# The context's keys, placed values and mask rows of the last layer's attention, made in an earlier layer

**Profiler page.** One profiled execution on the slowest core, in us unless ns is written; L12 is line 12 of the kernel. 1 busy time (PEld: TensorE's weight loads), 2 busy tenths in 40 slices (PEclk: granted clock), 3 DMA queues, 4 the chain that ended last, 5 costly groups with the idle time before them and its releaser, 6 DMA issues. The chain is left out here.

```text
span 889.8 us, 11028 instructions; the slowest of 8 cores (884.3 to 889.8 us)
## 1 busy us (share of the span) xinstructions
PE 676.5 (76%) x3732; PEld 487.7 (55%) x3732; DVE 519.2 (58%) x1458; ACT 317.2 (36%) x730; POOL 281.7 (32%) x312
## 2 busy tenths in 40 slices
PE   3688997599687879997499763475996697689772
PEld 2465543487565755553379643354786475347541
DVE  1866452356599988775551379637443565581544
ACT  2334444253251248774113220132541121226332
POOL 1960110111344335553090259323000435300120
PEclk9878999599768999999589865586996699599685
DMA  8202100000000033000000050005000020000000
GB/s 208 103 0 67 29 1 0 2 1 0 1 0 1 1 122 128 1 1 1 0 1 1 0 190 0 0 1 140 1 1 0 22 62 30 28 1 2 1 0 7
DMA packets 14140, 25.73 MB, mean 29 GB/s; under 512 B 2964, under 2 KB 11060, under 8 KB 13060
## 3 DMA queue, kind: packets, MB, share of 16 engines
q1 hardware_dynamic: 13348, 23.50, 9.2%
q0 software_dynamic: 736, 1.53, 0.5%
HBM read 20.23 MB, written 2.68 MB: 26 GB/s over the span
## 5 line engine op out<-in xcount | busy, mean ns | idle before, releaser
L303 POOL TENSOR_TENSOR stats<-stats,minus_half 128x4 f32<-128x4 f32 (+2 forms) x41 | 39.5, 994 | 233.3 <-DVE stats L277 133.7
L2276 POOL TENSOR_TENSOR prob<-prob,inv 128x385 f32<-128x385 f32 (+1 forms) x48 | 41.8, 872 | 43.9 <-DVE inv L2256 43.8
L1224 DVE TENSOR_REDUCE nmax<-psum 128x4 f32<-128x308 f32 x64 | 28.7, 475 | 27.5 <-PE psum L1050 25.6
L2149 PE MATMUL psum<-QK,XT 128*128 128x385 f32 (+1 forms) x96 | 41.0, 514 | 1.8 <-POOL prob L2270 1.4
L2173 PE MATMUL psum<-pT,in_L2w 128*128 128x512 f32 (+1 forms) x80 | 40.4, 593 | 0.0
L1676 PE MATMUL psum<-h_parts,signs 128*128 128x512 f32 x160 | 39.7, 402 | 0.7 <-ACT XT L462 0.7
L1184 ACT ACTIVATE in_L2w<-psum 128x512 f32<-128x512 f32 (+1 forms) x48 | 28.0, 595 | 32.1 <-PE psum L1082 31.6
L2248 DVE TENSOR_REDUCE nmax<-psum 128x5 f32<-128x385 f32 (+1 forms) x48 | 27.8, 580 | 15.0 <-PE psum L2149 15.0
L1718 DVE SCALAR_TENSOR_TENSOR h_parts<-psum,h_parts 128x512 fp32r<-128x512 f32 x32 | 21.1, 686 | 24.2 <-ACT h_parts L1699 24.2
L1676 PEld LDWEIGHTS psum<-h_parts,signs 128*128 128x128 f32 x160 | 30.4, 192 | 7.8 <-ACT XT L462 1.0
L2159 PEld LDWEIGHTS psum<-in_const,prob 128*128 128x128 f32 x160 | 19.9, 141 | 23.9 <-issue 16.0
(11 more groups left out here) (639 smaller groups left out, 1909.3 us busy)
## 6 DMA issues: line engine op xcount, KB each, us to landing
in_L2w<-in_L2w_dram SPq DMA_DIRECT2D x2, 2048.0 KB, 13.0
query_parts<-q_half SPq DMA_DIRECT2D x32, 64.0 KB, 2.0
in_L1wi<-in_L1wi_dram SPq DMA_DIRECT2D x1, 2048.0 KB, 9.8
in_L1wo<-in_L1wo_dram SPq DMA_DIRECT2D x1, 2048.0 KB, 15.8
in_L1wi<-b_rows SPq DMA_DIRECT2D x1, 2048.0 KB, 9.1
in_L<-in_L_dram SPq DMA_DIRECT2D x1, 1988.0 KB, 11.2
in_L<-in_L_dram SPq DMA_DIRECT2D x1, 1280.0 KB, 18.4
in_L<-in_L_dram SPq DMA_DIRECT2D x1, 1028.0 KB, 13.2
```

Source lines behind the costliest of these rows:

```text
L303: pool.tensor_tensor(st[j][0:n_rows, 0:tiles, 9], st[j][0:n_rows, 0:tiles, 8], k.half[0:n_rows, 0:tiles], ALU.pow).then_inc(S["ln_rs"], 1)
L1224: dve.tensor_reduce(nmax[j % 2][:, t, HG * g:HG * g + HG], bank(n % 2)[:, 0:SC].rearrange("p (h n) -> p h n", n=CTX), AX.X, ALU.max, negat ...
L2149: pe.matmul(scored(u), XT[j][:, t * P:(t + 1) * P], QK[:, FIRST[hg]:FIRST[hg + 1], j, :], start=True, stop=True).then_inc(S["scores"], 1)
L2276: pool.tensor_tensor(prob[u % R], prob[u % R], rep(inv[u % R], 2, CTX), ALU.mult).then_inc(S["norm"], 1)
```

**Starting point.**

| | before |
|---|---|
| measured, median of 3 | 925.61 us (938.07, 925.61, 893.31) |
| the profiled execution | 891.57 us, span 889.8 us on its slowest core (884.3 to 889.8) |
| busy in the span | PE 676.5, DVE 519.2, ACT 317.2, POOL 281.7 us |
| linear attention of layer 2 | starts near 510 us; its loop on GpSimd and VectorE runs from 521 to 564 us |
| last 8-wide attention | from 833.9 us to the copy of its last product at 862.7 us |

**Computes.**

```python
def _L3_xattn_ref(x, context, context_mask, Wq, Wk, Wv, Wo):
    DIM = 128
    CTX_DIM = 96
    HEADS = 16
    B, N, _ = x.shape
    M = context.shape[1]
    hd = DIM // HEADS
    scale = hd ** (-0.5)
    q = (x @ Wq).reshape(B, N, HEADS, hd).transpose(0, 2, 1, 3)
    k = (context @ Wk).reshape(B, M, HEADS, hd).transpose(0, 2, 1, 3)
    v = (context @ Wv).reshape(B, M, HEADS, hd).transpose(0, 2, 1, 3)
    scores = jnp.einsum('bhid,bhjd->bhij', q, k) * scale
    max_neg = -jnp.finfo(scores.dtype).max
    scores = jnp.where(context_mask[:, None, None, :], scores, max_neg)
    attn = jax.nn.softmax(scores, axis=-1)
    out = jnp.einsum('bhij,bhjd->bhid', attn, v)
    out = out.transpose(0, 2, 1, 3).reshape(B, N, DIM)
    return out @ Wo

# layers 2 and 3 of the whole (x: 4 x 512 x 128, ctx_768: 4 x 77 x 96)
x = _layernorm(x + _L2_attn_ref(x, ...), axis=-1)
x = _layernorm(x + _L2_xattn_ref(ctx_768, x, mask_BxS2_bk0, ...), axis=-1)
x = _layernorm(x + _L2_ffn_ref(x, ...), axis=-1)
x = _layernorm(x + _L3_attn_ref(x, ...), axis=-1)
x = _layernorm(x + _L3_xattn_ref(x, ctx_768, mask_BxS2_bf1, L3_xattn_Wq, L3_xattn_Wk, L3_xattn_Wv, L3_xattn_Wo), axis=-1)
x = _layernorm(x + _L3_ffn_ref(x, ...), axis=-1)
```

**Change tried.** A new class, `LastContext`, makes the per-head keys (`kblock`), the placed values (`VA`) and the mask rows in the linear attention of layer 2 and holds them in SBUF until the last layer. There the mask rows move from VectorE to GpSimd and the mover's identity and the values' copy from VectorE to ScalarE. The product of keys and head mask becomes 16 ScalarE copies of 77 columns out of PSUM, each scaled by a column of the head mask, in place of one VectorE multiply of 1,232 columns. The 12 placing matmuls write one PSUM bank, and one copy of 384 columns takes the place of three of 128. In the last layer these operations, and the waits on them, are gone.

```diff
--- before.py
+++ after.py
@@ -1303,7 +1303,7 @@
 
     R = 7
     EVERY = 3
-    S = k.signals("kT_ps kT kblock kblock_pool v_ps v mover zeros placed_ps placed padded qT_ps qT mask masked scores max less exp sums inv norm pT_ps pT wv_ps outT y "
+    S = k.signals("padded qT_ps qT masked scores max less exp sums inv norm pT_ps pT wv_ps outT y "
                   "yT step" + LN_SIGNALS + END_SIGNALS)
 
     bank = lambda n: k.psum[:, n, :]
@@ -1334,12 +1334,7 @@
 
     with k.scratch():
         st = [k.tmp(f"stats{j}", [P, nt, 10]) for j in L]
-        kT = k.tmp("kT", [P, len(L), CTX])
-        kblock = [k.tmp(f"kblock{j}", [P, H, CTX]) for j in L]
-        V = k.tmp("values", [CTX, len(L), D])
-        mover = k.tmp("mover", [CTX, BEFORE + CTX + AFTER])
-
-        VA = k.tmp("placed_values", [P, RUNS, GROUPS, len(L), WIDE])
+        kblock, VA, mrow = [k.last_context.kblock], k.last_context.VA, k.last_context.mrow
         qT = [k.tmp(f"qT{j}", [P, T]) for j in L]
         nmax = k.tmp("nmax", [P, R, HG]); sums = k.tmp("sums", [P, R, HG]); inv = k.tmp("inv", [P, R, HG])
 
@@ -1348,8 +1343,6 @@
         runs = k.group["L2w2"][:, 2 * T:2 * T + R * RUNS * P].rearrange("p (r n) -> p r n", r=R)
         prob = runs[:, :, 0:SC].rearrange("p r (h n) -> p r h n", h=HG)
         yT = k.tmp("yT", [P, T])
-        if mask is not None:
-            mrow = k.tmp("mask_rows", [P, HG, CTX], BF16)
         end = LaneEnd(k, S, st, io, y=y_bank, xT=y_bank)
 
         def score(u):
@@ -1357,34 +1350,17 @@
                 return prob[:, u % R, :, :]
             return bank(u % 4)[:, 0:SC].rearrange("p (h n) -> p h n", n=CTX)
 
-        def placing(b):
-
-            return bank(6 + b % 2)[:, 0:GROUPS * len(L) * WIDE].rearrange("p (g j n) -> p g j n", g=GROUPS, j=len(L))
-
         with nc.Block(no_gpsimd_drain=True) as block:
 
             @block.tensor
             def _(pe):
                 k.have(pe, group, "ctxw", "const")
-                context = k.ctxT_all[:, :, :].rearrange("p j n -> p (j n)") if len(L) > 1 else io.ctxT[0]
-                pe.matmul(bank(0)[:, 0:LC], wk, context, start=True, stop=True).then_inc(S["kT_ps"], 1)
-                for j in L:
-                    ins = pe.matmul(bank(1)[0:CTX, j * P:(j + 1) * P], io.ctxT[j], wv, start=True, stop=True)
-                ins.then_inc(S["v_ps"], 1)
                 for j in L:
                     pe.matmul(bank(4 + j)[:, 0:T], wq, XT[j], start=True, stop=True).then_inc(S["qT_ps"], 1)
 
-                pe.wait_ge(S["kT"], 1)
-                pe.wait_ge(S["v"], 1)
                 pe.wait_ge(S["qT"], len(L))
                 def scores(u):
                     j, hg, t = unit(u)
-                    if u % PER == 0:
-
-                        if j == 0:
-                            pe.wait_ge(S["kblock"], 1)
-                        else:
-                            pe.wait_ge(S["kblock_pool"], j)
                     if u >= 4:
 
                         before = u - 4
@@ -1408,24 +1384,9 @@
                                            w["ident"])
                     ins.then_inc(S["pT_ps"], 1)
 
-                def place(b):
-
-                    if b >= 2:
-
-                        pe.wait_ge(S["placed"], b - 1)
-                    out = placing(b).rearrange("p g j (h d) -> p h g j d", h=HG)
-                    values = V[:, :, :].rearrange("p j (g h d) -> p h g j d", g=GROUPS, h=HG)
-                    for h in range(HG):
-                        at = BEFORE + b * P - h * CTX
-                        ins = pe.matmul(out[:, h], mover[:, at:at + P], values[:, h], start=True, stop=True)
-                    ins.then_inc(S["placed_ps"], 1)
-
                 def weigh(g):
                     j, hg = divmod(g, GROUPS)
                     pe.wait_ge(S["pT"], nt * (g + 1))
-                    if g == 0:
-
-                        pe.wait_ge(S["placed"], RUNS)
                     if hg == 0 and j >= 1:
 
                         pe.wait_ge(S["outT"], j)
@@ -1443,15 +1404,12 @@
                     pe.matmul(y_bank(j)[:, 0:T], wo, outT[:, j % 2, :], start=True, stop=True).then_inc(S["y"], 1)
 
 
-                pe.wait_ge(S["mover"], 1)
                 pe.wait_ge(S["padded"], 1)
                 for s in range(-6, U + X_AT + 1):
                     if 0 <= s < U:
                         turn(s)
                     if s + 6 < U:
                         scores(s + 6)
-                    if 0 <= s + 4 < RUNS:
-                        place(s + 4)
                     g, rest = divmod(s - nt - 1, nt)
                     if rest == 0 and 0 <= g < G:
                         weigh(g)
@@ -1464,8 +1422,6 @@
 
             @block.scalar
             def _(act):
-                act.wait_ge(S["kT_ps"], 1)
-                act.activation(kT[:, :, :].rearrange("p j n -> p (j n)"), bank(0)[:, 0:LC], ACT.Copy).then_inc(S["kT"], 1)
                 for j in L:
                     act.wait_ge(S["qT_ps"], j + 1)
                     act.activation(qT[j][:, :], bank(4 + j)[:, 0:T], ACT.Copy, scale=float(DH) ** -0.5).then_inc(S["qT"], 1)
@@ -1484,9 +1440,6 @@
                         else:
                             act.wait_ge(S["less"], others(u))
                             act.activation(prob[:, u % R, :, :], prob[:, u % R, :, :], ACT.Exp).then_inc(S["exp"], 1)
-                    if 0 <= s + 2 < RUNS:
-                        act.wait_ge(S["placed_ps"], s + 3)
-                        act.activation(VA[:, s + 2, :, :, :], placing(s + 2), ACT.Copy).then_inc(S["placed"], 1)
                     u = s
                     if 0 <= u < U:
                         t, g = u % nt, u // nt
@@ -1518,16 +1471,6 @@
             def _(dve):
                 k.have(dve, "const")
                 c = Chain(dve, S["step"])
-                if mask is not None:
-                    dve.tensor_scalar(mrow[:, :, :], rep(mask[:, :], 1, HG), FAR, -FAR,
-                                      ALU.mult, ALU.add).then_inc(S["mask"], 1)
-                dve.wait_ge(S["kT"], 1)
-                dve.tensor_tensor(kblock[0][:, :, :], rep(kT[:, 0, :], 1, H), rep(w["headmask"], 2, CTX),
-                                  ALU.mult).then_inc(S["kblock"], 1)
-                dve.wait_ge(S["v_ps"], 1)
-                dve.tensor_copy(V[:, :, :], bank(1)[0:CTX, 0:len(L) * D].rearrange("p (j n) -> p j n", n=D)).then_inc(S["v"], 1)
-                dve.wait_ge(S["zeros"], 1)
-                dve.tensor_copy(mover[:, BEFORE:BEFORE + CTX], w["ident"][0:CTX, 0:CTX]).then_inc(S["mover"], 1)
                 for s in range(-5, U + X_AT + 1):
                     u = s + 2
                     if 0 <= u < U and not by_head(u):
@@ -1542,8 +1485,6 @@
                         if mask is not None:
                             if u >= R:
                                 dve.wait_ge(S["pT_ps"], u - R + 1)
-                            elif u == 0:
-                                dve.wait_ge(S["mask"], 1)
                             dve.tensor_tensor(prob[:, u % R, :, :], bank(u % 4)[:, 0:SC].rearrange("p (h n) -> p h n", n=CTX),
                                               mrow[:, :, :], ALU.add).then_inc(S["masked"], 1)
                             dve.wait_ge(S["masked"], u + 1)
@@ -1570,14 +1511,7 @@
 
             @block.gpsimd
             def _(pool):
-                pool.memset(mover[:, :], 0.0).then_inc(S["zeros"], 1)
                 pool.memset(runs[:, :, SC:], 0.0).then_inc(S["padded"], 1)
-                k.have(pool, "const")
-                pool.wait_ge(S["kT"], 1)
-                for j in L[1:]:
-
-                    pool.tensor_tensor(kblock[j][:, :, :], rep(kT[:, j, :], 1, H), rep(w["headmask"], 2, CTX),
-                                       ALU.mult).then_inc(S["kblock_pool"], 1)
                 for s in range(-2, U + X_AT + 1):
                     u = s + 2
                     if 0 <= u < U:
@@ -2599,7 +2533,8 @@
 
     SHARE = {"pool": (0, 10), "dve": (10, H)}
     S = k.signals("qkv_ps z expz qk vones relu_b1 b2_sum others others_b1 b1_ps b1_turned rows_ps rows rest_ps rest rest_high rest_left rest_mid rest_parts kv_in kv_prod inner inner_pool attn a_ps aT x_ob o_tok x1 n2 n2_ps n2T fc_ps h "
-                  "y step" + LN_SIGNALS + TAIL_SIGNALS + TWICE_SIGNALS)
+                  "y step" + LN_SIGNALS + TAIL_SIGNALS + TWICE_SIGNALS + LastContext.SIGNALS)
+    following = LastContext(k, S)
     with k.scratch():
 
         hT = [k.group["L1wi"][:, j * FC * T:(j + 1) * FC * T].rearrange("p (c n) -> p c n", c=FC) for j in L]
@@ -2631,6 +2566,7 @@
                                      rep(kv[j][:, :, :], 1, b - a), ALU.mult)
 
         table = ExpertRows(k, S)
+        following.scratch()
 
         with nc.Block(no_gpsimd_drain=True) as block:
 
@@ -2651,7 +2587,9 @@
                                         start=True, stop=True)
                     ins.then_inc(S["qkv_ps"], 1)
                 pe.wait_ge(S["qk"], 2)
+                following.tensor_keys(pe)
```

(65 more changed lines are left out.)

**Outcome.** Change in run time: -0.68%.

| | before | after |
|---|---|---|
| measured, median | 893.31 us (5 runs) | 887.97 us (5 runs, 885.79 to 906.0) |
| ratio | | 0.9932, 95% interval 0.9907 to 0.9957 |
| spans of the 8 cores in the profiled execution, mean | 887.3 us | 883.0 us |
| linear attention of layer 2, mean of 8 cores | 88.95 us | 88.93 us |
| last 8-wide attention, mean of 8 cores | 29.5 us | 25.1 us |

The kernel became faster by 0.7%, which is 3.8 to 8.3 us of 893.31 by the interval. The first three runs of before, from which the prediction started, held two disturbed ones; two more brought its median to 893.31 us, and the ratio is taken over undisturbed runs.

The account below looks back on a forecast made before the run. The last attention was taken as bound by serial set-up, then TensorE. Opening 1.6 us and placing 3 us, summed as 4.5, less 1.5 for the clock, 0 for layer 2: 3 us off 925.61 gives 922.6 us, range 886 to 935.

Parts of the forecast that it names:

- the clock: Last attention: without the placing TensorE idles early, so its clock may rise later or not at all; 1.5 us taken back.
- The opening: Last attention's start: the stream opens with the query matmul, 0.9 us earlier, only scores behind the query copy; 1.6 us saved.
- The placing leaves TensorE's stream: Last attention: 24 placing records leave, some 7 us with bubbles; VectorE's own work then sets the pace, so 3 us saved.
- The forecast idleness: Last attention: with the placing gone, TensorE idles for some 3 us early in the stage.
- No loss in layer 2: Layer 2's linear attention: added work, placing some 8 us, lies in idle time before the attention's turn; counted 0.

**Why the prediction was wrong.**

The change was forecast to save 3 us (0.32%); it saved 0.68% (0.43 to 0.93%), about 6.1 us of 893.31 by the ratio, and 4.3 us by the mean span of the eight cores in the profiled executions. The direction and the place were right. The size was missed by one term, the clock, which had the wrong sign. The forecast time of 922.6 us was counted from a median of three runs, 925.61 us; five runs gave 893.31, so the 887.97 us measured after the change is judged against that, by the saving. The forecast's sum also has a slip: its terms of 1.6 and 3 us make 4.6 and not 4.5.

**The main cause.** The last attention is read from the second copy of its transposed input to VectorE's sum with its projected result. Its scores are products 308 columns wide; the placing is twelve products 32 columns wide that stood between the first scores; the opening is what stood ahead of the first scores to make keys, values and mask rows. This stage fell from 29.9 us on seven of eight cores to 24.6 us on six of eight. Of these 5.3 us some 1.5 us are the shorter opening, and 3.8 us come from TensorE's clock, which rose to 1.00 from 2.5 to 3.9 us after the first scores instead of 15 to 16 us after them. That the clock carries nearly all of these 3.8 us is shown by the one core of the kernel before on which it rose early, after 4.3 us: with the same instructions in the same order its stage took 26.31 us, 3.6 us less than on the other seven. That the order of the work brings the early clock is shown by removing no work at all: with the kernel before changed only so that the placing stands behind the sixth score instead of the third, the stage took 26.05 to 26.22 us on all eight cores. And shown the other way round: with the kernel after given twelve unread matmuls of the placing's shape behind its first three scores, the stage was back at 28.82 to 28.92 us, while the same twelve, two slots later, left it at 24.58 to 24.68 us.

**The opening, forecast at 1.6 us: right.** From the start of the last input copy to the first scores 3.94 us passed before and 2.44 to 2.54 us after, so 1.4 to 1.5 us.

**The placing leaves TensorE's stream, forecast at 3 us: near in size, but the reason failed.** The forecast took the 7 us of TensorE's time and let VectorE's own pace eat 4 of them. With the opening kept and only the placing gone, 3.9 us were saved (26.05 against 29.93 us). But this is no price of the placing's work: with the opening gone and matmuls of its shape put back in its old slots, the stage took 24.6 us, as without them. And on the core with the early clock the stage with all its placing took 26.31 us, which already was less by those 3.6 us. So the work cost almost nothing at full clock, where one score and one placing take 1.41 us and VectorE waited 1.9 us for scores in the whole stage; at half clock they take 2.74 us, and VectorE waited 5.3 us.

**The clock, forecast as a loss of 1.5 us: wrong, and the step that failed.** The argument was that a TensorE without the placing would idle early and that its clock would rise later or not at all. It took idle time early in the stage as what delays the rise. The traces say otherwise, on core 0 of each kernel: before, TensorE was busy without a gap from 836 to 847 us and stayed at 0.50; after, it worked 1.60 us of the 4 us from 838 to 842 and had 1.00. So the term was not a loss of 1.5 us but, on most cores, the 3.8 us gained above. What preceded the early rises were scores 308 columns wide in a row: six of them in the kernel after and with the placing moved back or away, three of them with the query product only 0.47 us ahead. What preceded the late ones was a run of such scores broken by products of 32 columns, after three scores with 1.2 us of idle time ahead of them, or after a single score; the one early core of the kernel before is the exception, as its clock rose just behind three scores and their 1.35 us of idle time, with narrow products already running. In these runs the narrow products with their weight loads kept the engine busy in the profile for 9 us (842 to 851 us on core 0, broken after one score) and 11 us (836 to 847, before) at 0.50. That it is their width, and not something else about them, is not shown.

The forecast idleness did cost something, on few cores: on two of eight cores of the kernel after the clock fell back to 0.50 for 6.8 us, behind two stretches of 3 us in which TensorE worked 1.10 and 1.79 us, and the stage took 26.6 us instead of 24.6. On one more core it fell for less than 4 us and the stage stayed at 24.59 us. The clock's two states are also what the Trainium skill's page "TensorE: Matmul & The Clock Gate" describes in the section "What's actually happening": "the default state is throttled, and activity releases the throttle." The traces agree that there are two levels, 0.50 and 1.00. They also show that an engine which the profile shows as fully busy for 11 us can still be held at the lower one. The same page of the Trainium skill tells in the section "HAM oscillation — how this bites in real kernels" of waits that bring the throttle back. The two cores above agree with it in kind, with 2.70 us as the longest idle gap of core 6 ahead of the fall; but core 0, with the same instructions, worked 1.41 and 1.79 us of the same two stretches and kept 1.00, so idle time alone doesn't tell the cores apart.

**No loss in layer 2: right.** The linear attention took 88.95 us before and 88.93 us after, as the mean of eight cores. The placing took 5.30 us there and TensorE still idled 7.30 us behind it. It was forecast to take some 8 us and end near 558 us; it ended at 556.2 on the slowest core.

**What stays open.** No run tells exactly what decides the moment of the rise. One of 16 cores of the kernel before, over two executions, had it early with the same order of work. In every kernel the clock had fallen to 0.50 ahead of the first scores, at a moment that differs by core (in the first execution 7.8 to 8.9 us ahead on the seven late cores and 9.4 on the early one; in the second 5.3 to 9.3 us on eight late ones), and whether the rise depends on that moment too was not tested. Nor was the placing behind the sixth score seen with a late clock, so a part of its 3.8 us may come without the clock. The whole kernel's time moved by more than this effect from run to run, so the 4.3 us of mean span and the 6.1 us of the ratio can't be brought closer together: the interval of the ratio holds both.

**What to carry to other kernels.**

Where a stage opens at half clock, look at what TensorE does in its first few microseconds, and try its wide products in a row, with no narrow ones and no waits among them; here a different order of the same instructions was worth 3.8 us of 29.9. Removing work from a stream and moving it out of the way can be the same thing: try the reordering first, as it needs no memory that lives through two layers. Gains that pass through a two-level clock need not add up: here either of two changes was enough for the early clock.

**What was not expected of the hardware.**

- TensorE stayed at 0.50 of its clock through 11 us without a gap in its busy time (836 to 847 us on core 0 before), when 32-column products with weight loads of 128 columns stood between the 308-column scores. In layer 2's linear attention of the same kernel 64 records of 8-column products ran for 13.80 us (527.00 to 540.80 on core 4), TensorE was busy all of the 10 us from 530 to 540, and the clock stayed at 0.50 there too.
- Twelve added matmuls cost 0.0 us of the stage or 4.2 us, by two slots of difference in where they stand (24.6 against 28.8 us).
- With the clock high, three pairs of added score products, some 3.8 us of TensorE's time, lengthened the stage by 0.4 us at most (24.59 to 25.03 us).
